# Router gates from a tanh on ScalarE, fewer vector operations for the row places, and the value projection and the prefix at other units

## The chip, the cores and the metric

The kernel runs on one core of one Trainium2 chip. The metric is the device time of one execution in microseconds (us). TensorE is called PE here, VectorE DVE, ScalarE ACT, GpSimd POOL, SyncE SP, as in the profile.

## The reference

The program is one transformer layer over x of shape (8, 512, 256), all in fp32, with a second input ctx of shape (8, 512, 192):

```python
x = x + tanh(g_xattn) * cross_attention(layernorm(x), ctx)      # 4 heads of 64, softmax over 512 keys
z = layernorm(x)
# router: 8 experts, the two best of each token, their probabilities normalised to 1
logits = ln(z) @ router_w.T + router_b
topw, topi = top_k(softmax(logits), 2);  gates = topw / sum(topw)
# each expert: layer norm with its own scale and bias, 256 -> 1024 -> 256 with an exact gelu
x = x + tanh(g_ffn) * sum(gates * expert(z))
```

With two experts left, the second gate is exp(d) / (1 + exp(d)) with d = second logit - first logit (never positive), and the first is 1 / (1 + exp(d)). The same second gate is 0.5 + 0.5 * tanh(d / 2), and first minus second is -tanh(d / 2).

## The kernel before

The kernel is written engine by engine, in one program for each, with semaphores between them. The order on each engine is the order of the code.

**Attention.** Eight batches of 512 tokens are worked off in 16 units each (4 blocks of 128 tokens by 4 heads). In unit u, PE transposes the probabilities of unit u (`turn`), makes the scores of unit u+2 (`scores`) and multiplies the probabilities of unit u-1 with the values (`weigh`). DVE takes the row maximum of the scores (`row_max`, L1535) and splits the turned probabilities into a high and a low fp16 half (L1408, `pT_lo`). ACT takes the exponential (L832) and the high half (L846). At units 5, 9 and 14, and at unit 0 of the next batch, DVE also divides one block of the output by its sums (`normalise`, L1543 and L1545).

**Side steps.** Between these, side steps are sown in: for the next batch (batch b+1) the turned x (`xT0`, `xT1`), keys, queries and values (`k`, `q`, `v0`, `v1`), and for the batch before (b-1) the turned attention output `oT`, the output projection `out`, the turned normalised rows `zT`, the router's `logits`, and the `prefix`, a count by matmuls of how many tokens before this one chose each expert. The table `UNIT_OF` says at which unit each stands. On PE a whole number u means "before `weigh` of unit u", u + 0.5 means "behind it". ACT and DVE do their part of a step at the whole part of that number, at the unit's end. Two PSUM banks (`bank_m`) are used in turn by the steps in the order of the table.

**Routing.** For each batch DVE does a chain of small operations on 32 values a partition: `routing(b, n)` with n = 0 to 4 (the best expert), 5 (mask it), 6 to 10 (second best), 11 (sum of the two one-hot masks for the prefix, and d), 12 to 16 (the gates from ACT's exponential, L1314 to L1326). The table `ROUTE` says in which gap of which unit each n stands. `places` (L1332 to L1342) turns the prefix into row numbers. With these `scatter` on POOL writes each token's normalised row twice into the DRAM rows of its experts, two batches later (`scatter(b-2)` in batch b, from b = 2 on).

**POOL's order in a batch**: `ctx_low`, `residual`, `w1_scale` twice (L668), the low halves of xT, `scale_of_z` (L650 to L658, nine small operations in a chain that give ACT the scales for `normalise_z`, L799 and L802, at units 7 and 8), `w1_low` twice (L663), the low halves of zT (L685), `scale_of_x`, `scatter(b-2)` (L677, eight indirect DMAs). In the last batch `w1_low` and a scatter stand ahead of `scale_of_z`.

**Experts.** After attention come 36 tiles of 256 rows: load the rows, turn them (L1110), `rows_split` on DVE and `rows_high` on ACT (L887), `hidden` on PE, `gelus` on ACT (L898), `split_hidden` on DVE (L1579, L1581), `back` on PE, `finish_rows` on DVE (L1588 to L1607), and an adding scatter by POOL. The first tiles run between the last side steps of batch 7; DVE there does `finish_rows(0)`, `split_hidden(1)`, the routing's n = 12 to 16, `places`, `rows_split(3)`, then `plan_mixed` (L1487 to L1465, the table of tiles), `split_hidden(2)`, `finish_rows(1)`.

## Time and profile before

| | |
|---|---|
| Median of 3 runs | 819.25 us (816.61 to 820.26) |
| The profiled execution | 823.07 us |
| Its span, first to last instruction | 821.3 us |
| Attention (to the last `weigh`) | to about 371 us of the span |
| Busy PE / DVE / ACT / POOL | 715.9 / 620.0 / 438.7 / 375.5 us |
| Granted PE clock, mean | 0.946 of full |

The profiled execution is 3.8 us above the median. A trace row gives the start in us from the span's start, the duration, the engine, the line, the operation, what it writes and reads, how many such instructions are merged, and in brackets how long the engine sat idle just before and who released it. Operations of one engine are pipelined: one may start before the one ahead of it ends, so that the distance of two starts is what an operation takes of its engine. The granted clock is a share of full speed: 1.00 is 2.4 GHz and 0.50 is 1.2 GHz.

### The profile page before, as it was taken

The page shows a single profiled execution, that of the slowest core. Times are in us where ns is not written, and L with a number is a line of the kernel's source. Part 1 is how long each engine was busy: PE and PEld are TensorE (multiplying, and loading weights), DVE is VectorE, ACT ScalarE, POOL GpSimd, SP SyncE. Part 2 cuts the span into 40 slices and gives each one's busy share as a digit, 9 for nine tenths or more (in the row PEclk, how much of TensorE's full clock was granted, in tenths as well). Part 3 has the DMA queues.
Part 4 walks back from the last instruction along what each step waited for, and adds up shares of the span by engine and source line. Part 5 has one row for each costly group of instructions (what it writes and reads, how often), then busy time and mean ns, then how long its engine had stood idle before and what let it go on. Part 6 is the DMA issues. An engine that isn't in the chain of part 4 may idle for free.

```text
span 821.3 us, 22704 instructions
## 1 busy us (share of the span) xinstructions
PE 715.9 (87%) x7172; PEld 589.4 (72%) x7173; DVE 620.0 (75%) x1519; ACT 438.7 (53%) x873; POOL 375.5 (46%) x339
## 2 busy tenths in 40 slices
PE   3699989797979796667688899999999999999993
PEld 1367767676767675445477789988998989999983
DVE  3478988888888989786568877776776777777771
ACT  3388888787878785562644233343333333333330
POOL 4364647868686879525044223331313422233333
PEclk9789999999999999766899999999999999999997
DMA  6524436453636262565435223544365323323322
GB/s 179 143 73 130 130 98 151 128 150 129 154 126 155 98 191 76 170 188 168 142 79 149 46 40 51 156 98 98 43 182 113 58 47 50 51 39 51 51 27 26
DMA packets 68718, 86.89 MB, mean 106 GB/s; under 512 B 7200, under 2 KB 61728, under 8 KB 68448
## 3 DMA queue, kind: packets, MB, share of 16 engines
q1 hardware_dynamic: 55120, 67.63, 29.3%
q0 software_dynamic: 13520, 18.23, 13.1%
q8 instruction: 47, 0.77, 0.4%
q14 instruction: 31, 0.25, 0.1%
HBM read 44.25 MB, written 29.00 MB: 89 GB/s over the span
## 4 chain that ended last, share of the span: by engine, by line
PE 60%; DVE 15%; ACT 7%; issue 6%; DMA 5%; POOL 5%; DVEq 1%; SPq 0%; ACTq 0%; POOLq 0%
PE psum L961 51%; PE psum L1045 4%; PE psum L985 3%; DVE arena L1408 2%; DVE neg_max L1535 2%; POOL expert_rows L677 2%; DMA rows_r<-expert_rows 2%; ACT arena L832 2%; DMA stage<-in_w2T 2%; PE psum L1110 1%; DVE late L1581 1%; DMA acc_rows<-v_y,y_idx 1%; ACT rows_w L802 1%; DVE v_z L1564 1%; DVEq L370 1%
## 5 line engine op out<-in xcount | busy, mean ns | idle before, releaser
L961 PE MATMUL psum<-v_z,w_hi 128*128 128x256 f16 (+1 forms) x1280 | 194.5, 264 | 11.6 <-ACT late L898 6.2
L961 PE MATMUL psum<-arena,late 128*128 x1728 | 197.8, 275 | 7.2 <-DVE v_y L1607 2.7
L898 ACT ACTIVATE late<-psum,b_s 128x256 f32<-128x256 f32 (+1 forms) x320 | 124.3, 451 | 136.7 <-PE psum L961 136.2
L961 PEld LDWEIGHTS psum<-arena,late 128*128 128x128 f16 x1728 | 170.4, 99 | 29.0 <-issue 8.1
L961 PE MATMUL psum<-v_z,w_lo 128*128 128x256 f16 x512 | 140.9, 275 | 0.0
L961 PEld LDWEIGHTS psum<-v_z,w_hi 128*128 x1280 | 120.4, 99 | 26.2 <-issue 13.6
L745 POOL DMA_INDIRECT out<-v_y,y_idx x40 | 63.7, 1594 | 147.7 <-DVE v_y L1607 105.6
L745 POOL DMA_INDIRECT acc_rows<-v_y,y_idx x32 | 51.7, 1615 | 149.9 <-DVE v_y L1607 133.2
L832 ACT ACTIVATE arena<-psum,neg_max 128x512 f32<-128x512 f32 x128 | 88.5, 692 | 28.8 <-DVE neg_max L1535 28.2
L1581 DVE TENSOR_TENSOR late<-late 128x512 f16<-128x512 f32 x144 | 99.3, 693 | 4.7
L1408 DVE TENSOR_TENSOR arena<-psum,arena 128x512 f16<-128x512 f32 x128 | 87.3, 682 | 10.3 <-ACT arena L846 10.3
L1535 DVE TENSOR_REDUCE neg_max<-psum 128x1 f32<-128x512 f32 x128 | 87.2, 681 | 7.3 <-PE psum L961 5.7
L1045 PE MATMUL psum<-ident,arena 128*128 128x128 f32 x512 | 85.8, 293 | 6.6 <-ACT arena L832 6.5
L887 ACT ACTIVATE v_z<-v_z 128x512 f16<-128x512 f32 x36 | 22.7, 630 | 121.4 <-DVE v_z L1564 121.4
L1579 DVE CAST late<-late 128x512 f16<-128x512 f32 x136 | 58.5, 430 | 32.4 <-ACT late L898 27.7
L846 ACT ACTIVATE arena<-psum 128x512 f16<-128x512 f32 x128 | 77.1, 602 | 6.7 <-PE psum L1045 6.5
L961 PE MATMUL psum<-arena 128*128 128x512 f16 x256 | 80.3, 398 | 0.0
L1045 PEld LDWEIGHTS psum<-ident,arena 128*128 128x128 f32 x512 | 60.3, 150 | 10.0 <-ACT arena L832 7.0
L961 PEld LDWEIGHTS psum<-v_y,arena 128*128 128x128 f16 x768 | 33.1, 103 | 38.0 <-DVE arena L1408 25.8
L961 PE MATMUL psum<-v_y,arena 128*128 128x65 f16 x768 | 37.6, 203 | 20.4 <-DVE arena L1408 20.4
L961 PEld LDWEIGHTS psum<-v_z,w_lo 128*128 x512 | 50.7, 99 | 6.4
L1564 DVE TENSOR_SCALAR v_z<-psum,els_s,elb_s 128x256 f32<-128x256 f32 (+1 forms) x80 | 37.4, 512 | 20.7 <-issue 17.4
(229 smaller groups left out, 1169.0 us busy)
## 6 DMA issues: line engine op xcount, KB each, us to landing
arena<-arena SPq DMA_DIRECT2D x96, 128.0 KB, 2.4
rows_r<-expert_rows SPq DMA_DIRECT2D x32, 260.0 KB
stage<-in_w1T SPq DMA_DIRECT2D x16, 512.0 KB
stage<-in_w2T SPq DMA_DIRECT2D x16, 512.0 KB
arena<-in_x SPq DMA_DIRECT2D x8, 512.0 KB, 4.1
late<-in_x SPq DMA_DIRECT2D x8, 512.0 KB, 4.7
acc_rows<-late SPq DMA_DIRECT2D x8, 512.0 KB, 3.1
arena<-in_ctxT SPq DMA_DIRECT2D x8, 384.0 KB, 5.6
```

The source lines that it names most:

```text
L745: pool.indirect_dma_start(to, bass.IndirectOffsetOnAxis(ap=y_idx[par][:, s:s + 1], axis=0), y_out[par][:, s, :], None, compute_op=ALU.add) ...
L832: act.activation(prob[t], bank_s[t], ACT.Exp, bias=neg_max[:, t:t + 1]).then_inc(exp_done, 1)
L846: act.activation(pT_hi[t], bank_t[t], ACT.Copy).then_inc(pT_hi_done, 1)
L898: last = act.activation(hid[:, m, cols], bank_h[m][:, cols], ACT.Gelu, bias=b1_s[:, bass.ds(e * HC + 2 * m + i, 1)], scale=1.0 / W_SCALE)
L961: last = pe.matmul(dst, a, b_, start=start and i == 0, stop=stop and i == len(pairs) - 1)
L985: last = pe.transpose(dst[:, j * P:(j + 1) * P], src[:, j, c * P:(c + 1) * P], ident[:, :])
L1045: last = pe.transpose(bank_t[t][:, k * P:(k + 1) * P], prob[t][:, k * P:(k + 1) * P], ident[:, :])
L1408: v.tensor_tensor(pT_lo[t], bank_t[t], pT_hi[t], ALU.subtract).then_inc(pT_lo_done, 1)
L1535: v.tensor_reduce(neg_max[:, t:t + 1], bank_s[t], AX.X, ALU.max, negate=True).then_inc(max_done, 1)
L1564: last = v.tensor_scalar(z_aff[:, c, s * wide:(s + 1) * wide], bank[:, c * TILE + s * wide:c * TILE + (s + 1) * wide], els_s[:, col], elb_ ...
L1579: v.tensor_copy(h_hi[h][:, cols], hid[:, m, :]).then_inc(h_hi_done, 1)
L1581: v.tensor_tensor(h_lo[h][:, cols], hid[:, m, :], h_hi[h][:, cols], ALU.subtract).then_inc(h_lo_done, 1)
```

## The change

1. **Gates.** `gap` on ACT takes tanh(d/2) in place of exp(d), and ACT itself then writes both gate columns with one Identity (scale and bias tanh(g_ffn)/2) and one Copy (scale -tanh(g_ffn)). DVE's n = 12 to 16 are gone, in the batches and behind the last one. POOL's scatter waits for ACT's columns too. `gap` moves from unit 14 to 15. Two small DVE operations in the setup make the scales.
2. **Places.** The two products and the two sums become one of each, over 64 values in place of 32.
3. **Order.** The value half `v0` moves from 10.5 to 11, `v1` from 11.5 to 13 (behind `logits`), `prefix` from 15.5 to 15, ahead of `weigh` of that unit. The routing chain n = 0 to 11 is spread over units 12 to 14 in pieces of two. The layer norm of x on ACT goes from units 13, 13, 14, 14 to 13, 14, 14, 15.

```diff
-        hot1, hot2 = sb("hot1", [P, NT_TOK, E]), sb("hot2", [P, NT_TOK, E])
+        hots = sb("hots", [P, 2, NT_TOK, E])
+        hot1, hot2 = hots[:, 0, :, :], hots[:, 1, :, :]
...
-                   "zT0": 9.5, "zT1": 10, "v0": 10.5, "v1": 11.5, "logits": 12, "prefix": 15.5}
+                   "zT0": 9.5, "zT1": 10, "v0": 11, "logits": 12, "v1": 13, "prefix": 15}
-        AT = {"ctx_high": 0, "z_norm": (7, 7, 8, 8), "gap": 14, "w1_high": (4, 5), "x_stats": (6, 7, 8, 9), "x_norm": (13, 13, 14, 14),
+        AT = {"ctx_high": 0, "z_norm": (7, 7, 8, 8), "gap": 15, "w1_high": (4, 5), "x_stats": (6, 7, 8, 9), "x_norm": (13, 14, 14, 15),
-        ROUTE = {(12, 3): (0, 1, 2, 3, 4, 5), (13, 0): (6,), (13, 1): (7,), (13, 3): (8, 9, 10, 11), (14, 2): (12,),
-                 (14, 3): (13,), (15, 0): (14,), (15, 1): (15, 16)}
+        ROUTE = {(12, 3): (0, 1, 2, 3), (13, 0): (4, 5), (13, 1): (6, 7), (14, 0): (8, 9), (14, 1): (10, 11)}
...
+                pool.wait_ge(gates_written, b + 1)
...
-                act.activation(top[:, 5, :], top[:, 4, :], ACT.Exp).then_inc(gap_exp, 1)
+                act.activation(top[:, 5, :], top[:, 4, :], ACT.Tanh, scale=0.5).then_inc(gap_tanh, 1)
+                act.wait_ge(gates_done, 1)
+                act.wait_ge(gap_tanh, b + 1)
+                act.activation(rows_w[b % 2][:, :, D + COL_G2], top[:, 5, :], ACT.Identity, bias=gf_half[:, 0:1], scale=gf_half[:, 0:1])
+                act.activation(rows_w[b % 2][:, :, D + COL_DG], top[:, 5, :], ACT.Copy, scale=gf_less[:, 0:1]).then_inc(gates_written, 1)
...
-            CHAIN = 18
+            CHAIN = 13
...
-                elif n == 12:
-                    v.wait_ge(gap_exp, b + 1)
-                    v.tensor_scalar(top[:, 6, :], top[:, 5, :], 1.0, None, ALU.add).then_inc(chain, 1)
-                elif n == 13:
-                    v.wait_ge(chain, c + 11)
-                    v.reciprocal(top[:, 6, :], top[:, 6, :]).then_inc(chain, 1)
-                elif n == 14:
-                    v.wait_ge(chain, c + 12)
-                    v.tensor_scalar(top[:, 6, :], top[:, 6, :], gf[:, 0:1], None, ALU.mult).then_inc(chain, 1)
-                elif n == 15:
-                    v.wait_ge(chain, c + 13)
-                    v.tensor_tensor(rows_w[b % 2][:, :, D + COL_G2], top[:, 6, :], top[:, 5, :], ALU.mult).then_inc(chain, 1)
-                elif n == 16:
-                    v.wait_ge(chain, c + 14)
-                    v.tensor_tensor(rows_w[b % 2][:, :, D + COL_DG], top[:, 6, :], rows_w[b % 2][:, :, D + COL_G2], ALU.subtract)
-                c = b * CHAIN + 14
+                c = b * CHAIN + 10
-                v.tensor_tensor(tmp8[:, :, :], hot1[:, :, :], place[:, :, :], ALU.mult)
-                v.tensor_tensor(tmp8b[:, :, :], hot2[:, :, :], place[:, :, :], ALU.mult).then_inc(chain, 1)
+                v.tensor_tensor(placed[:, :, :, :], hots[:, :, :, :], place[:, :, :].unsqueeze(1).to_broadcast([P, 2, NT_TOK, E]), ALU.mult).then_inc(chain, 1)
-                v.tensor_reduce(slot_f[:, 0, :], tmp8[:, :, :], AX.X, ALU.add).then_inc(chain, 1)
-                v.tensor_reduce(slot_f[:, 1, :], tmp8b[:, :, :], AX.X, ALU.add).then_inc(chain, 1)
-                v.wait_ge(chain, c + 4)
+                v.tensor_reduce(slot_f[:, :, :], placed[:, :, :, :], AX.X, ALU.add).then_inc(chain, 1)
+                v.wait_ge(chain, c + 3)
...
+            v.tensor_scalar(gf_half[:, :], gf[:, :], 0.5, None, ALU.mult)
+            v.tensor_scalar(gf_less[:, :], gf[:, :], -1.0, None, ALU.mult)
...
-            for n in range(12, 17):
-                routing(B - 1, n)
```

Where the instructions stand, for DVE first: batch 1, units 13 and 14 of the program before, from a row maximum on. `neg_max` is the row maximum, `arena<-psum,arena` the low half of the turned probabilities, `top`, `tmp`, `hot` the routing.

```order
L1535 TENSOR_REDUCE neg_max<-psum 128x1
L1278 TENSOR_REDUCE top<-logit 128x4
L1408 TENSOR_TENSOR arena<-psum,arena 128x512
L1280 TENSOR_TENSOR tmp<-logit,top 128x32
L1282 TENSOR_TENSOR tmp<-tmp,code 128x32
L1286 TENSOR_REDUCE top<-tmp 128x4
L1288 TENSOR_TENSOR hot<-code,top 128x32
L1309 TENSOR_TENSOR hot<-hot 128x32
L1310 TENSOR_TENSOR top<-top 128x4
L1535 TENSOR_REDUCE neg_max<-psum 128x1
L1408 TENSOR_TENSOR arena<-psum,arena 128x512
```

The same place of the program now:

```order
L1527 TENSOR_REDUCE neg_max<-psum 128x1
L1295 TENSOR_TENSOR hots<-code,rows_b 128x32
L1308 SCALAR_TENSOR_TENSOR logit<-hots,logit 128x32
L1400 TENSOR_TENSOR arena<-psum,arena 128x512
L1285 TENSOR_REDUCE top<-logit 128x4
L1287 TENSOR_TENSOR tmp<-logit,top 128x32
L1355 SCALAR_TENSOR_TENSOR v_z<-psum,v_z 128x8x64
L1527 TENSOR_REDUCE neg_max<-psum 128x1
L1289 TENSOR_TENSOR tmp<-tmp,code 128x32
L1293 TENSOR_REDUCE top<-tmp 128x4
L1400 TENSOR_TENSOR arena<-psum,arena 128x512
```

The second value half (`v_z`) has come into unit 13 from unit 11, and the end of the routing chain has gone from unit 13 into unit 14.

On DVE, unit 15 of the same batch before, from the low half on (gates, then places):

```order
L1408 TENSOR_TENSOR arena<-psum,arena 128x512
L1323 TENSOR_TENSOR rows_b<-top 128x4
L1326 TENSOR_TENSOR rows_b<-top,rows_b 128x4
L1332 TENSOR_TENSOR place<-psum,base 128x32
L1335 TENSOR_TENSOR base<-psum,base 128x8
L1336 TENSOR_TENSOR tmp<-hot,place 128x32
L1337 TENSOR_TENSOR tmp8b<-hot,place 128x32
L1339 TENSOR_REDUCE slot_f<-tmp 128x4
L1340 TENSOR_REDUCE slot_f<-tmp8b 128x4
L1342 CAST slot_i<-slot_f 128x8
```

and now:

```order
L1400 TENSOR_TENSOR arena<-psum,arena 128x512
L1324 TENSOR_TENSOR place<-psum,base 128x32
L1327 TENSOR_TENSOR base<-psum,base 128x8
L1328 TENSOR_TENSOR placed<-hots,place 128x64
L1330 TENSOR_REDUCE slot_f<-placed 128x8
L1332 CAST slot_i<-slot_f 128x8
```

The gates are gone from DVE and the places are five operations in place of seven.

On ACT behind attention, between the gelus of expert tiles 1 and 2, before (`late` is the hidden layer, `v_z` the rows of a tile):

```order
L911 ACTIVATE late<-late 128x512 x4
L873 ACT_TABLE_LOAD
L873 ACTIVATE top<-top 128x4
L887 ACTIVATE v_z<-v_z 128x512
L370 TENSOR_LOAD tile_expert
L370 ISA x2
L898 ISA
L898 ACT_TABLE_LOAD
L898 ACTIVATE late<-psum,b_s 128x256
```

and now:

```order
L918 ACTIVATE late<-late 128x512 x4
L876 ACTIVATE top<-top 128x4
L879 ACTIVATE rows_w<-top,gf_half 128x4
L880 ACTIVATE rows_w<-top,gf_less 128x4
L894 ACTIVATE v_z<-v_z 128x512
L372 TENSOR_LOAD tile_expert
L372 ISA x2
L905 ISA
L905 ACTIVATE late<-psum,b_s 128x256
```

Both table loads have gone, and two small activations have come; no other table load is added or removed anywhere.

## Rows read from the trace of the kernel before

**Rows 1.** The page, busy time of PE over the span.
```profile
PE 715.9 (87%) x7172; PEld 589.4 (72%) x7173; DVE 620.0 (75%) x1519; ACT 438.7 (53%) x873; POOL 375.5 (46%) x339
```

**Rows 2.** Windows, PE alone: stretch, length, busy (instructions), clock, DMA share, GB/s.
```profile
222.78:224.09 1.31, 1.31 (x18) 1.00 1.15 236
224.09:237.22 13.13, 8.97 (x136) 0.99 0.76 230
...
237.22:240.22 3.00, 3.00 (x23) 0.50 0.00 0
278.24:281.24 3.00, 3.00 (x43) 1.00 0.02 5
```

**Rows 3.** PE in order of time, two waits of that stretch.
```profile
229.60 0.54 PE L961 MATMUL psum<-v_z,arena 128*128 128x65 f16 x12 [1.22 <-DVE arena L1408]
...
237.22 1.09 PE L985 MATMUL psum<-ident,late 128*128 128x128 f32 x4 [1.69 <-DVE late L1545]
```

**Rows 4.** DVE in order of time, same stretch.
```profile
224.93 0.69 DVE L1365 SCALAR_TENSOR_TENSOR v_y<-psum,v_y 128x512 f16<-128x512 f32 x1 [0.56 <-ACT v_y L786]
225.53 0.68 DVE L1535 TENSOR_REDUCE neg_max<-psum 128x1 f32<-128x512 f32 x1
...
232.27 0.23 DVE L1314 TENSOR_SCALAR top<-top 128x4 f32<-128x4 f32 x1
...
232.63 0.68 DVE L1535 TENSOR_REDUCE neg_max<-psum 128x1 f32<-128x512 f32 x1
233.22 0.22 DVE L1320 TENSOR_SCALAR top<-top,gf 128x4 f32<-128x4 f32 x1
233.35 0.69 DVE L1408 TENSOR_TENSOR arena<-psum,arena 128x512 f16<-128x512 f32 x1
233.95 0.16 DVE L1323 TENSOR_TENSOR rows_w<-top 128x4 f32<-128x4 f32 x1
...
234.23 0.18 DVE L1332 TENSOR_TENSOR place<-psum,base 128x32 f32<-128x32 f32 x1
...
236.66 0.42 DVE L1545 TENSOR_TENSOR late<-psum,p_inv 128x256 f32<-128x256 f32 x1
```

**Rows 5.** POOL in order of time, batches 5 and 6, and two in batch 7.
```profile
263.11 1.16 POOL L685 TENSOR_TENSOR late<-rows_r,late 128x512 f16<-128x512 f32 x1 [0.88 <-ACT rows_r L782]
...
286.88 2.27 POOL L685 TENSOR_TENSOR arena<-rows_r,arena 128x512 f16<-128x512 f32 x2
289.23 0.20 POOL L650 TENSOR_TENSOR rs<-mv,minus 128x4 f32<-128x4 f32 x1
...
289.90 1.04 POOL L652 TENSOR_TENSOR rs<-rs,half 128x4 f32<-128x4 f32 x1 [0.18 <-POOL rs L651]
...
293.90 0.20 POOL L658 TENSOR_TENSOR rs<-rs 128x4 f32<-128x4 f32 x1 [0.18 <-POOL rs L657]
...
302.66 1.16 POOL L685 TENSOR_TENSOR late<-rows_r,late 128x512 f16<-128x512 f32 x1 [0.88 <-ACT rows_r L782]
...
336.83 1.96 POOL L652 TENSOR_TENSOR rs<-rs,half 128x4 f32<-128x4 f32 x1 [0.18 <-POOL rs L651]
```

**Rows 6.** ACT in order of time: batch 4, batch 6, batch 7.
```profile
230.93 0.20 ACT L873 ACTIVATE top<-top 128x4 f32<-128x4 f32 x1
...
294.83 1.08 ACT L802 ACTIVATE rows_w<-late,rs 128x256 f32<-128x256 f32 x2
...
342.72 1.09 ACT L802 ACTIVATE rows_b<-late,rs 128x256 f32<-128x256 f32 x2 [2.94 <-POOL rs L658]
```

**Rows 7.** Behind attention in order of time: ACT, then DVE, then PE.
```profile
426.04 1.28 ACT L898 ACT_TABLE_LOAD   x1
...
421.59 0.16 DVE L1314 TENSOR_SCALAR top<-top 128x4 f32<-128x4 f32 x1
...
422.54 0.18 DVE L1332 TENSOR_TENSOR place<-psum,base 128x32 f32<-128x32 f32 x1
...
436.25 0.62 DVE L1607 TENSOR_SCALAR v_y<-v_y,gate 128x256 f32<-128x256 f32 x2
...
437.01 7.09 PE L961 MATMUL psum<-arena,late 128*128 x48 [2.74 <-DVE v_y L1607]
```

More of the change, by code:

```diff
@@ L188, in build @@
         logit, logit2 = sb("logit", [P, NT_TOK, E]), sb("logit2", [P, NT_TOK, E])
-        hot1, hot2 = sb("hot1", [P, NT_TOK, E]), sb("hot2", [P, NT_TOK, E])
+        hots = sb("hots", [P, 2, NT_TOK, E])
+        hot1, hot2 = hots[:, 0, :, :], hots[:, 1, :, :]
+        placed = sb("placed", [P, 2, NT_TOK, E])
+        gf_half, gf_less = sb("gf_half", [P, 1]), sb("gf_less", [P, 1])
         hot16 = sb("hot16", [P, NT_TOK, E], F16)
-        tmp8, tmp8b = sb("tmp8", [P, NT_TOK, E]), sb("tmp8b", [P, NT_TOK, E])
+        tmp8 = sb("tmp8", [P, NT_TOK, E])
         top = sb("top", [P, 8, NT_TOK])
@@ L239, in build @@
         x_bn, z_bn = sem("x_bn"), sem("z_bn")
-        gap_done, gap_exp = sem("gap_done"), sem("gap_exp")
-        rows_ready, rows_sent = sem("rows_ready"), sem("rows_sent")
+        gap_done, gap_tanh = sem("gap_done"), sem("gap_tanh")
+        rows_ready, rows_sent, gates_written = sem("rows_ready"), sem("rows_sent"), sem("gates_written")
         stage_scaled, stage_hi, stage_lo = sem("stage_scaled"), sem("stage_hi"), sem("stage_lo")
@@ L1287, in argmax @@
                 else:
-                    ins = v.tensor_tensor(hot[:, :, :], code[:, :, :], first_of.unsqueeze(2).to_broadcast(OF_TOKENS), ALU.is_equal)
+                    ins = v.tensor_tensor(hot, code[:, :, :], first_of.unsqueeze(2).to_broadcast(OF_TOKENS), ALU.is_equal)
                 ins.then_inc(chain, 1)
@@ L1300, in routing @@
                     v.wait_ge(chain, c + 5)
-                    v.scalar_tensor_tensor(out=logit2[:, :, :], in0=hot1[:, :, :], scalar=FAR_BELOW, in1=logit[:, :, :],
+                    v.scalar_tensor_tensor(out=logit2[:, :, :], in0=hot1, scalar=FAR_BELOW, in1=logit[:, :, :],
                                            op0=ALU.mult, op1=ALU.add).then_inc(masked, 1)
@@ L1308, in routing @@
                     v.wait_ge(chain, c + 10)
-                    v.tensor_tensor(hot16[:, :, :], hot1[:, :, :], hot2[:, :, :], ALU.add).then_inc(gap_done, 1)
+                    v.tensor_tensor(hot16[:, :, :], hot1, hot2, ALU.add).then_inc(gap_done, 1)
                     v.tensor_tensor(top[:, 4, :], top[:, 2, :], top[:, 0, :], ALU.subtract).then_inc(gap_sub, 1)
-                elif n == 12:
-                    v.wait_ge(gap_exp, b + 1)
-                    v.tensor_scalar(top[:, 6, :], top[:, 5, :], 1.0, None, ALU.add).then_inc(chain, 1)
-                elif n == 13:
-                    v.wait_ge(chain, c + 11)
-                    v.reciprocal(top[:, 6, :], top[:, 6, :]).then_inc(chain, 1)
-                elif n == 14:
-                    v.wait_ge(chain, c + 12)
-                    v.tensor_scalar(top[:, 6, :], top[:, 6, :], gf[:, 0:1], None, ALU.mult).then_inc(chain, 1)
-                elif n == 15:
-                    v.wait_ge(chain, c + 13)
-                    v.tensor_tensor(rows_w[b % 2][:, :, D + COL_G2], top[:, 6, :], top[:, 5, :], ALU.mult).then_inc(chain, 1)
-                elif n == 16:
-                    v.wait_ge(chain, c + 14)
-                    v.tensor_tensor(rows_w[b % 2][:, :, D + COL_DG], top[:, 6, :], rows_w[b % 2][:, :, D + COL_G2], ALU.subtract)
             def places(b, step):
-                c = b * CHAIN + 14
+                c = b * CHAIN + 10
                 v.wait_ge(side_mm, step.n + 1)
```

## The prediction

> **What bounds the kernel now.** I read the page's busy times first, then windows over PE, then PE's waits, then the other engines in order of time around them. PE is busy 715.9 of 821.3 us [rows 1], so most of what can be won is where it waits. The windows show it within attention. At the end of a batch (from unit 12 to unit 0 of the next) PE is busy 8.97 of 13.13 us, so 4.16 us are idle; ahead of it, a value half is 1.31 us of PE at full load [rows 2]. PE's rows name who ends the waits: DVE, by the low half (L1408) and at last by the division of the output (L1545), 1.22 and 1.69 us in the two shown [rows 3]. DVE's own rows say why: from the row maximum at 225.53 to the end of the division at 236.66 + 0.42 it goes from one operation to the next, 11.55 us for five units, with the router's small operations between [rows 4]. This stretch comes at the end of batches 1 to 5 with waits like these, and in batch 6 once more.
>
> The clock adds to it. In the 3 us behind the wait of 1.69 us the granted clock is 0.50 (1.2 GHz), a batch later in the same place 1.00 (2.4 GHz) [rows 2]. Three of the five boundaries have the 0.50, those from 155.04, 196.18 and 237.22. From the end of one wait to the next is 278.24 - 237.22 = 41.02 us with such a dip; without one the period is 302.66 - 263.11 = 39.55 us [rows 2, 5]. So a dip costs 1.5 us.
>
> POOL has to be read as well, as it is about to be asked for more speed. From the low half of zT at 263.11 it runs through `scale_of_x`, a scatter, `ctx_low`, `residual`, `w1_scale` and the low halves of xT, which end at 286.88 + 2.27 = 289.15, and `scale_of_z` starts at 289.23: it waited for nobody. Its last operation ends at 293.90 + 0.20 = 294.10 [rows 5], and ACT starts to use it at 294.83 [rows 6]. From there to the next low half of zT at 302.66 it is a path over ACT and PE that the change doesn't touch. So there is a loop through POOL with about 0.08 + 0.65 us of slack (0.73 less some 0.1 for the signal): a batch with a scatter in it can't be shorter than 39.55 - 0.73 = 38.8 us.
>
> **The change part by part.** *DVE's stretch.* The gates leave it: 232.63 - 232.27 = 0.36, 233.35 - 233.22 = 0.13 and 234.23 - 233.95 = 0.28 us [rows 4], together 0.77. Places have two operations less at about 0.13, and two that are twice as long; the trace has none of 64 values in this place, so between 0 and 0.26, and I take 0.13. The value half that comes in costs 225.53 - 224.93 = 0.60 us [rows 4]. The stretch gets 0.3 us shorter. How the routing chain is cut up I cost at nothing: the same operations, now more often with a long one between two that depend on each other, which can only help by a few tenths.
>
> *PE ahead of the stretch.* One value half leaves units 10 to 11, where PE was the bound, and goes into unit 13, where PE sat idle: 1.31 us [rows 2]. DVE's wait of 0.56 us ahead of its value half [rows 4] says that DVE was not what held units 10 and 11, so the stretch starts 1.3 us earlier. Gain per boundary by PE, ACT and DVE alone: 1.3 + 0.3 = 1.6 us. Bounds: 0.3 if PE's part gives nothing, 4.16 if all idle time went.
>
> *Waits that it adds.* On ACT, behind PE's value half in unit 13, an exponential is queued; PE's next transposes wait for that, and DVE's value part stands ahead of the next row maximum. PE reaches the half some 1.3 us earlier than DVE needs it, so I cost it at nothing; without that cover it is up to 0.6 us (the operation itself again) a batch. On PE the prefix now stands ahead of `weigh` and the transposes of the next unit, and it waits for the end of the routing chain; in my count PE stands there for about 1 us, out of the 4.16 that it idles anyhow. On ACT the gates are three operations in place of one, at 0.20 us each [rows 6], and a wait for its own result, some 0.8 us, ahead of an exponential. DVE is at the places then, which covers them; if not, 0.3 us. The trace has no 4-element activation with a scale and a bias from memory.
>
> The Trainium skill, ScalarE: Activation LUTs, section on what ACT_TABLE_LOAD costs, gives an activation with immediates 186 ns plus 0.83 ns per element and about 93 ns more for each pointer operand. The row of 0.20 us agrees with the first; by the page the other two would take about 0.38 and 0.28 us (an estimate from its figures), the three 0.25 us more than by the row. By the row the sum below is 10.0 us, by the page, if nothing covers it at the one boundary that POOL doesn't hold, 9.8.
>
> *POOL takes over.* Without a dip, 39.55 would become 37.95 us. The loop through POOL allows 38.8. So: batch 1 to 2 has no scatter yet (it comes from batch 2 on) and gains 1.6. Of the next four, three had a dip: 41.02 - 38.8 = 2.2 each, 6.6 in all, and a dip that stays would cost only what it adds over POOL's floor, 37.95 + 1.5 - 38.8 = 0.65. The fourth gains 39.55 - 38.8 = 0.75. I take the dips as gone: the last wait gets shorter, and the rest of the idle time is cut in smaller pieces.
>
> *Last batch.* The gain at the end of batch 6 is covered: POOL works from 302.66 on through two scatters to the scales, and ACT has waited 2.94 us for them at 342.72 [rows 5, 6]. I count nothing; without that cover it would be 1.6. One POOL row there takes 1.96 us against 1.04 for the same operation in batch 6 [rows 5], while DVE writes a weight piece: with DVE ahead by another amount this can turn out 1 us better or worse.
>
> *Behind attention.* DVE goes without a real gap from the gates (421.59) over the places (422.54), `plan_mixed` and `finish_rows(1)` to 436.87, and PE waits 2.74 us for that until 437.01 [rows 7]. The gates (0.95) and 0.13 of the places are gone: 1.1 us. The two table loads of ACT, 1.28 us each [rows 7], are no term of their own, as DVE's `plan_mixed` ends last.
>
> *The setup* has two small operations more on DVE, at most 2 x 0.23 us, hidden or not: nothing counted.
>
> **Sum.** 1.6 + 6.6 + 0.75 + 1.1 = 10.0 us. Against its own time: 823.07 - 10.0 = 813.0. The profiled execution is 3.8 us above the median of the runs shown. If the timed runs have the same dips, 819.25 - 10.0 = 809.2. If they have none, the three dips (4.5) can't be won again: 819.25 - 5.5 = 813.7. I take 810.5, nearer to the first, since the dips are a steady pattern in this trace.
>
> **The rivals.** *POOL doesn't bind* (0.15): all five boundaries gain 1.6, the three dips go. For it: 0.08 and 0.65 us are small numbers from one batch. Against: POOL's rows have no idle time ahead of 289.23. 5 x 1.6 + 4.5 + 1.1 = 13.6, so 805.6.
>
> *No dips in the timed runs* (0.12): 813.7, as above.
>
> *The value half jams unit 13* (0.17): DVE waits for PE and ACT there what PE has won before. Each boundary gains 0.3, the dips stay: 5 x 0.3 + 1.1 = 2.6, so 816.6. For it: PE, ACT and DVE are within some tenths of each other in that unit. Against: POOL's floor hides a loss of up to 0.85 in four of the five.
>
> *The prefix holds PE* (0.05), slower: the routing chain now ends in unit 14, ahead of the prefix. Slips it by one unit, 11.55 / 5 = 2.3 us, then `weigh` and the transposes behind it are late by as much: 2.3 - 1.6 = 0.7 lost at five boundaries, 3.5, with dips at the two that had none, 3.0, less 1.1: 824.6. It decides from a slip of over 1.6 us. Against: 1 us of wait is already in my count, and PE had 4.16 idle.
>
> That the change doesn't do what it says is ruled out by the order of the instructions. My forecast has 0.51.
>
> **Range and chances.** From the rival of POOL down to somewhat below it, and up to the jam: 804.5 to 816.5; the forecast's own is 808 to 813.5. What a measurement of this kernel can tell from no change is about 0.5%, 4.1 us: faster is below 815.2. Faster holds the forecast, the first two rivals (0.78), same the jam (0.16 of it), slower the last with some of the jam (0.06).
>
> **What would show it.** The value half in unit 13 with PE busy; the window from unit 12 to the wait at oT some 1.6 us nearer and PE's last wait well below 1.69 us; granted clock 1.00 in the 3 us behind it; zT's low half on POOL every 38.8 us from batch 2 on, and ACT in unit 7 idle until POOL's last scale (that tells POOL's floor from its rival). Behind attention no table load between the gelus, and `finish_rows(1)` 1.1 us nearer to `logits`. It is wrong if DVE waits for ACT in unit 13, if PE waits over 2 us at the prefix, or if dips come at other places, where I have no row for them.

## The result and the profile after

The changed kernel takes 810.29 us, the median of 4 runs (808.5 to 810.81), against 819.75 us for the kernel before on the same chip (4 runs, 816.61 to 824.68): ratio 0.9879, 95% interval 0.9849 to 0.9909, some 9.5 us less. The forecast was 810.5. The profiled execution took 808.5 us with a span of 806.8 (before 823.07 and 821.3): 14.5 us less, more than the 10.0 of the sum. Most of what follows is about where these 14.5 us lie, and which of them are the change's.

The page's busy times of the changed kernel, to be held against [rows 1]:

```profile
PE 709.1 (88%) x7172; PEld 582.9 (72%) x7173; DVE 609.9 (76%) x1465; ACT 439.2 (54%) x887; POOL 376.9 (47%) x339
```

DVE has 54 instructions less and 10 us less of work. PE runs the same 7172 instructions in 6.8 us less; their number and their sizes are as before, and busy time by mean granted clock is nearly the same, 715.9 x 0.946 = 677 and 709.1 x 0.957 = 679. So the 6.8 us are the clock under them.

The low half of zT on POOL (the second of its two pieces) marks each batch at the same point. It answers to the first row of [rows 5]. POOL of the changed kernel in order of time (start, duration, engine, line, operation, idle time before it and who ended that):

```profile
135.03 1.16 POOL L688 TENSOR_TENSOR late<-rows_r,late 128x512 f16<-128x512 f32 x1 [1.65 <-ACT rows_r L785]
137.07 1.16 POOL L688 TENSOR_TENSOR late<-rows_r,late 128x512 f16<-128x512 f32 x1 [0.88 <-ACT rows_r L785]
...
175.99 1.16 POOL L688 TENSOR_TENSOR late<-rows_r,late 128x512 f16<-128x512 f32 x1 [0.88 <-ACT rows_r L785]
...
199.80 2.26 POOL L688 TENSOR_TENSOR arena<-rows_r,arena 128x512 f16<-128x512 f32 x2
202.03 0.19 POOL L652 TENSOR_TENSOR rs<-mv,minus 128x4 f32<-128x4 f32 x1
...
206.70 0.20 POOL L660 TENSOR_TENSOR rs<-rs 128x4 f32<-128x4 f32 x1 [0.18 <-POOL rs L659]
...
214.76 1.16 POOL L688 TENSOR_TENSOR late<-rows_r,late 128x512 f16<-128x512 f32 x1 [0.88 <-ACT rows_r L785]
```

And ACT behind POOL's last scale, which answers to the first long row of [rows 6]:

```profile
205.85 0.20 ACT L802 ACTIVATE rows_w<-tok_f 128x4 f32<-128x4 f32 x1
206.93 1.09 ACT L805 ACTIVATE rows_w<-late,rs 128x256 f32<-128x256 f32 x2 [0.88 <-POOL rs L660]
```

POOL goes from the low half of xT (until 202.06) to `scale_of_z` at 202.03 without a wait, its last scale ends at 206.90, and ACT, which started 294.83 - 294.10 = 0.73 us behind POOL's end in the kernel before, now has nothing to do for 0.88 us and starts 0.03 us behind it. That is the loop through POOL, closed. From one low half of zT to the next it is 214.76 - 175.99 = 38.77 us, where the floor was put at 38.8. The low halves of batches 1 to 6 stand at these times (us from the start), with the steps between them:

```
before  100.49  139.96  181.05  222.10  263.11  302.66    39.47  41.09  41.05  41.01  39.55
after    99.23  137.07  175.99  214.76  253.55  292.31    37.84  38.92  38.77  38.79  38.76
```

PE's waits, in the batch before and at the same division of the output as in [rows 3]:

```profile
184.90 0.17 PE L968 MATMUL psum<-hot,before 128*128 128x8 f16 x1 [0.78 <-DVE hot L1316]
...
187.38 0.66 PE L1052 MATMUL psum<-ident,arena 128*128 128x128 f32 x4 [0.21 <-ACT arena L835]
...
189.35 0.63 PE L992 MATMUL psum<-ident,late 128*128 128x128 f32 x4 [0.89 <-DVE late L1537]
```

The prefix costs PE a wait of 0.78 us (the forecast had about 1 us), and the wait of 1.69 us in front of oT is 0.89 us. Windows over PE alone, as [rows 2] (stretch, length, busy, granted clock, DMA share, GB/s):

```profile
177.04:189.35 12.31, 10.32 (x152) 1.00 0.68 208
189.35:192.35 3.00, 3.00 (x43) 1.00 0.49 179
228.50:231.50 3.00, 3.00 (x43) 1.00 0.31 116
```

The first starts at the same transposes and ends at the same wait at oT as the second of [rows 2], but holds the value half too. With the half, that work took 1.31 + 13.13 = 14.44 us and takes 12.31, and 2.0 us are idle where it had 4.16. Behind it the granted clock is 1.00, which is 2.4 GHz, where [rows 2] had 0.50.

On DVE the value half stands in the stretch with no wait ahead of it, where [rows 4] had 0.56, and the places come with two operations less:

```profile
220.89 0.19 DVE L1287 TENSOR_TENSOR tmp<-logit,top 128x32 f32<-128x32 f32 x1
221.00 0.69 DVE L1355 SCALAR_TENSOR_TENSOR v_y<-psum,v_y 128x512 f16<-128x512 f32 x1
221.60 0.68 DVE L1527 TENSOR_REDUCE neg_max<-psum 128x1 f32<-128x512 f32 x1
...
225.26 0.18 DVE L1324 TENSOR_TENSOR place<-psum,base 128x32 f32<-128x32 f32 x1
225.48 0.17 DVE L1327 TENSOR_TENSOR base<-psum,base 128x8 f32<-128x8 f32 x1
225.56 0.21 DVE L1328 TENSOR_TENSOR placed<-hots,place 128x64 f32<-128x64 f32 x1
225.81 0.22 DVE L1330 TENSOR_REDUCE slot_f<-placed 128x8 f32<-128x64 f32 x1
```

ACT in unit 13 did wait for PE's value half (the row at 220.09 in its own list has 1.15 us of idle time), but the exponentials behind it came in time for DVE. The gates on ACT:

```profile
224.65 0.21 ACT L876 ACTIVATE top<-top 128x4 f32<-128x4 f32 x1
224.95 0.39 ACT L879 ACTIVATE rows_w<-top,gf_half 128x4 f32<-128x4 f32 x1
225.25 0.28 ACT L880 ACTIVATE rows_w<-top,gf_less 128x4 f32<-128x4 f32 x1
225.44 0.67 ACT L835 ACTIVATE arena<-psum,neg_max 128x512 f32<-128x512 f32 x1
```

They take 0.39 us with scale and bias from memory and 0.28 us with the scale alone. By the Trainium skill (ScalarE: Activation LUTs, what ACT_TABLE_LOAD costs) each pointer operand adds some 93 ns; the trace agrees, 0.39 - 0.21 = 0.18 for two and 0.07 for one. ACT's wait for its own result is 224.95 - 224.86 = 0.09 us, and from the tanh to the exponential behind the gates it is 225.44 - 224.65 = 0.79 us. The forecast's "some 0.8 us" fits if it stands for all of this; for the wait alone it would be far too much.

In batch 7 POOL's scales are followed by ACT at

```profile
331.25 1.09 ACT L805 ACTIVATE rows_b<-late,rs 128x256 f32<-128x256 f32 x2 [3.29 <-POOL rs L660]
```

342.72 - 331.25 = 11.5 us nearer than in [rows 6]. Behind attention, ACT, DVE and PE, to be held against [rows 7]:

```profile
412.61 0.63 ACT L894 ACTIVATE v_z<-v_z 128x512 f16<-128x512 f32 x1 [6.58 <-DVE v_z L1556]
413.55 3.02 ACT L905 ACTIVATE late<-psum,b_s 128x256 f32<-128x256 f32 x8 [0.32 <-issue]
...
409.77 0.18 DVE L1324 TENSOR_TENSOR place<-psum,base 128x32 f32<-128x32 f32 x1
...
423.72 0.62 DVE L1599 TENSOR_SCALAR v_y<-v_y,gate 128x256 f32<-128x256 f32 x2
...
424.48 0.28 PE L968 MATMUL psum<-arena,late 128*128 x1 [3.27 <-DVE v_y L1599]
```

No table load stands between the gelus. The wait's end on PE is 437.01 - 424.48 = 12.5 us nearer, the end of the span 14.5.

### The profile page after: what moved, and what is told of

Read it like the earlier page. It is cut to its first block, busy times and chain, and to the rows that moved or that the text cites. A ratio compares the mean times of both kernels' runs of the same rounds, so it can differ in the third digit from the quotient of the medians.

```text
span 806.8 us, 22680 instructions
## 1 busy us (share of the span) xinstructions
PE 709.1 (88%) x7172; PEld 582.9 (72%) x7173; DVE 609.9 (76%) x1465; ACT 439.2 (54%) x887; POOL 376.9 (47%) x339
## 4 chain that ended last, share of the span: by engine, by line
PE 52%; DVE 13%; POOL 11%; ACT 10%; issue 9%; DMA 3%; DVEq 1%; ACTq 0%; SPq 0%; POOLq 0%
PE psum L968 47%; POOL expert_rows L680 3%; PE psum L1052 2%; ACT arena L835 2%; POOL stage L670 2%; DMA stage<-in_w2T 2%; DVE late L1573 1%; ACT arena L849 1%; PE psum L1117 1%; DVE arena L1400 1%; POOL arena L638 1%; DVE neg_max L1527 1%; PE psum L992 1%; DVE v_z L1556 1%; POOL arena L688 1%
## 5 line engine op out<-in xcount | busy, mean ns | idle before, releaser
L748 POOL DMA_INDIRECT acc_rows<-v_y,y_idx x32 | 53.6, 1674 | 147.0 <-DVE v_y L1599 129.9
L1052 PEld LDWEIGHTS psum<-ident,arena 128*128 128x128 f32 x512 | 57.8, 147 | 19.4 <-ACT arena L835 16.0
```

Of the source, the lines that this page charges most:

```text
L748: pool.indirect_dma_start(to, bass.IndirectOffsetOnAxis(ap=y_idx[par][:, s:s + 1], axis=0), y_out[par][:, s, :], None, compute_op=ALU.add) ...
L1052: last = pe.transpose(bank_t[t][:, k * P:(k + 1) * P], prob[t][:, k * P:(k + 1) * P], ident[:, :])
```

## The experiments

Each kernel is the one before or the changed one with the edit shown; ratios are to the kernel before, timed beside it on the same chip. "Steps" are those between the low halves of zT, as in the list above.

**The order alone.** The kernel before, with the changed table of units and a routing table that cuts its 17 pieces in the same way; gates and places as before.

```diff
-"v0": 10.5, "v1": 11.5, "logits": 12, "prefix": 15.5}
+"v0": 11, "logits": 12, "v1": 13, "prefix": 15}
-"x_norm": (13, 13, 14, 14)
+"x_norm": (13, 14, 14, 15)
-ROUTE = {(12, 3): (0, 1, 2, 3, 4, 5), (13, 0): (6,), ...}
+ROUTE = {(12, 3): (0, 1, 2, 3), (13, 0): (4, 5), (13, 1): (6, 7), (14, 0): (8, 9), (14, 1): (10, 11),
+         (14, 3): (12,), (15, 0): (13, 14), (15, 1): (15, 16)}
```

> The order alone: value halves at 11 and 13, prefix at 15, routing spread over units 12 to 14, norm of x spread; gates stay on DVE (n = 12 to 16 in units 14 and 15) and places stay seven operations. Theory (PE, ACT and DVE alone would bring a batch to about 37.8 us, but a batch with a scatter can't be under POOL's 38.8): the stretch starts 1.3 us earlier and is 0.6 us longer, so 0.7 to 0.9 us a boundary, just enough to come down from 39.5 to the floor. Low halves of zT on POOL every 38.8 to 39.0 us from batch 2 on, first period 38.7; nothing behind attention (1.1 us less than the whole change). Total 811 to 814, against 810.3 of the whole change. If POOL were no floor and the parts simply added up, it would be half the gain, about 815.

Measured: 812.64 us (5 runs), ratio 0.9899 (0.9867 to 0.9931). Steps 38.57, 38.90, 38.82, 38.74, 38.69. PE's wait at oT is still about 1.7 us, as the gates still stand on DVE ahead of the division; what is won lies in front of it.

**Gates and places alone.** The changed kernel with the old units and routing pieces.

```diff
-"v0": 11, "logits": 12, "v1": 13, "prefix": 15}
+"v0": 10.5, "v1": 11.5, "logits": 12, "prefix": 15.5}
-"gap": 15
+"gap": 14
-"x_norm": (13, 14, 14, 15)
+"x_norm": (13, 13, 14, 14)
-ROUTE = {(12, 3): (0, 1, 2, 3), (13, 0): (4, 5), ...}
+ROUTE = {(12, 3): (0, 1, 2, 3, 4, 5), (13, 0): (6,), (13, 1): (7,), (13, 3): (8, 9, 10, 11)}
```

> Gates on ACT and the shorter places alone, with the old table of units (values at 10.5 and 11.5, prefix at 15.5, gap in unit 14, routing as before). Theory: the stretch on DVE gets 0.9 us shorter, a batch 38.6, so POOL's floor of 38.8 binds again from batch 2 on: this half alone also gives nearly the whole gain, 810 to 813, unless dips of the clock stay, as PE's waits are not filled here: each that stays adds up to 1.4 us. By simple addition of parts it would be about 815.

Measured: 810.87 us (5 runs), ratio 0.9863 (0.983 to 0.9896). Steps 38.68, 38.95, 38.79, 39.21, 38.79, the fourth with a dip of the clock in it, at about 226.0 to 229.4 us, ahead of the wait at oT. The wait at oT is 1.28 us in the batch before that one. Either part alone has nearly the whole effect: the two ratios cannot be told from the changed kernel's 0.9879.

**The values put back.** The changed kernel with the two value halves where they were.

```diff
-"v0": 11, "logits": 12, "v1": 13, "prefix": 15}
+"v0": 10.5, "v1": 11.5, "logits": 12, "prefix": 15}
```

> The whole change but with the value halves back at 10.5 and 11.5 (ahead of logits). Theory: PE's 1.3 us return to units 10 and 11, the DVE stretch loses the 0.6 us half, so PE, ACT and DVE would allow 38.6 to 38.8 us a batch, at POOL's floor. First period 38.7 against 37.8, others equal to the whole change within 0.2: total 0.5 to 1.5 us more than the whole change, plus up to 1.4 for each dip that comes back behind the longer wait of PE. If the value halves were what made the gain, the periods would go back to 39.5 (and 41.0 with dips).

Measured: 811.83 us (5 runs), ratio 0.9884 (0.9856 to 0.9912). Steps 38.41, 38.95, 38.84, 38.83, 38.83. Only the first step, in which POOL has no scatter, shows the value half: 38.41 against 37.84.

**A lighter POOL, under both orders.** `residual` on POOL adds the bias to 4 of 256 columns only in batches 1 to 5 (the bias of the other columns is left out there); nothing else changes.

```diff
+cols = 4 if 1 <= b <= 5 else D
-pool.tensor_tensor(x2, x2, tanh_bo[:, :]...
+pool.tensor_tensor(x2[:, :, 0:cols], x2[:, :, 0:cols], tanh_bo[:, 0:cols]...
```

On the changed kernel:

> The whole change with POOL's residual for batches 1 to 5 cut to 4 of 256 columns (the bias of the attention output is left out for the other columns of those batches), 2.2 us less on POOL in each batch from 2 to 6. Theory: POOL's loop falls to 36.6 us, and the low halves of zT come every 37.8 to 38.0 us instead of 38.8: 4 x 0.9 = 3.6 us less than the whole change, 806 to 807.5. If POOL is not the floor, nothing changes: 810.

On the kernel before:

> The kernel before with the same cut of POOL's residual in batches 1 to 5 (bias left out for 252 of 256 columns there). Theory: before the change POOL was not the bound of a batch, its slack was 0.7 us without a dip and 2.2 with one, so nothing changes: same as the kernel before within its scatter, periods 39.5, and 41.0 with a dip. If a lighter POOL is worth 3 to 4 us by itself, whatever the rest, it shows here too: 816 to 818.

Measured on the changed kernel: 807.18 us (5 runs), ratio 0.9825 (0.9796 to 0.9854). Steps 37.73, 37.73, 37.79, 38.15, 37.78. POOL now waits for DVE's statistics ahead of its scales, and ACT no longer for POOL:

```profile
199.77 0.20 POOL L653 TENSOR_TENSOR rs<-mv,minus 128x4 f32<-128x4 f32 x1 [0.42 <-DVE mv L1249]
```

On the kernel before: 818.58 us (10 runs), ratio 0.9984 (0.9963 to 1.0005), nothing that can be measured. So the 2.1 us that the edit takes off POOL in each of these batches are worth nothing under the old order, where the steps stay at 39.5, and about 1 us at each of four boundaries in the changed kernel, where they go from 38.8 to 37.8. That is POOL's floor shown, from both sides; and that a lighter POOL speeds up the other engines by itself is ruled out by the old order's 39.5. (The fourth step, 38.15, has no dip of the clock in it. DVE pauses there for issue for 0.28 us behind the places, and PE waits 1.26 us at oT instead of 0.89. The fourth step of two kernels below has the same, 39.05 for the gates and places alone and 38.13 for the early scales.)

Its profile has a second thing to tell. The same order as before, but steps of 39.49, 39.53, 39.49, 39.56 and 39.56: none of the three dips behind the wait at oT, span 816.0 us against 821.3. PE at the wait at oT, and a window over the 3 us behind it:

```profile
232.99 0.63 PE L986 MATMUL psum<-ident,late 128*128 128x128 f32 x4 [1.69 <-DVE late L1546]
```

```profile
232.99:235.99 3.00, 3.00 (x43) 1.00 0.00 0
```

The wait is 1.69 us long as at 237.22 in [rows 3], and the granted clock behind it is 1.00, where [rows 2] had 0.50. The length of this one wait doesn't decide the dip; the kernel before itself has the same wait at 278.24 with a clock of 1.00 behind it [rows 2].

This execution isn't free of dips in the batches: it has one in its first step, ahead of the wait at oT, behind two waits of PE for DVE of 1.23 and 0.83 us:

```profile
110.12:112.54 2.42, 2.42 (x25) 0.50 0.55 190
```

The granted clock is 0.50 from about 109.2 to 112.6 us, and the step is 39.49 us, no longer than the others; PE's wait at oT behind it is 0.77 us instead of 1.69. So what a dip costs depends on where it falls: 1.5 us behind the wait at oT, and nothing here, where PE would have waited for DVE anyway. With the gates and places alone, where PE's waits are shorter, the dip ahead of the wait at oT costs part of that: the wait ends 230.99 - 216.19 = 14.80 us behind the low half of zT instead of 191.66 - 177.40 = 14.26, and the step is 39.21 instead of 38.79.

**Each part alone, with the lighter POOL.** The first two kernels again, with the edit of `residual`, to see whether the parts add up once POOL doesn't bind.

The order alone:

> The order alone, with POOL's residual cut to 4 columns in batches 1 to 5 (bias left out there). With POOL off the path, the parts should show in every batch what they gave at the one boundary without a scatter: 38.6 us a batch, 0.8 more than all together with a light POOL (37.8). If POOL's floor were no floor, the same 38.8 as with the full residual.

Gates and places alone:

> Gates and places alone, with the same cut of POOL's residual. As for the order alone: 38.6 to 38.7 us a batch, plus 1.4 behind each dip of the clock. Both parts alone gain 0.8 to 0.9 of the 39.5, both together 1.7: with a light POOL they add up, under the full one either is enough to reach 38.8.

Measured: order 811.05 us (4 runs), ratio 0.9896 (0.9851 to 0.9942), steps 38.55, 38.81, 38.79, 38.63, 40.12 (a dip in the last, behind the wait at oT); gates and places 812.3 us (5 runs), ratio 0.9916 (0.9872 to 0.996), steps 38.68, 38.72, 38.69, 39.05, 38.68. Without POOL's floor and without a dip, a boundary of the old order takes 39.5 us, each part alone 38.7 in the mean (the fourth step of the gates and places left out), both 37.75. The parts are worth some 0.8 us each and nearly add up, to 1.6 of 39.5 - 37.75 = 1.75. POOL's floor of 38.8 happens to lie just where one part alone gets to, so the second part gains nothing from batch 2 on.

**Table loads back between the gelus.** An exponential of four elements, whose result nobody reads, behind the last gates on ACT.

```diff
 gap(B - 1)
+act.activation(top[:, 7, :], top[:, 4, :], ACT.Exp)
 rows_high(3)
```

> The whole change with one more ACT operation behind the last gap, an Exp of the same 4 elements into an unused row, so that the two table loads between the gelus of tiles 1 and 2 come back. Theory (DVE's plan_mixed ends last there, the loads were no term): both loads back, second gelus start 1.3 us later, PE's finish_rows(1) wait ends at the same distance from logits, total within 0.5 us of the whole change, 810.3. If the removed loads were part of the gain: 1.3 to 2.6 us more, 811.6 to 812.9.

Measured: 809.95 us (4 runs), ratio 0.9886 (0.9865 to 0.9907). ACT, with both loads back, and PE at the wait that ends this part:

```profile
406.89 1.28 ACT L939 ACT_TABLE_LOAD   x1
...
414.36 1.28 ACT L905 ACT_TABLE_LOAD   x1 [0.27 <-issue]
415.66 2.66 ACT L905 ACTIVATE late<-psum,b_s 128x256 f32<-128x256 f32 x7
```

```profile
416.74 0.39 PE L969 MATMUL psum<-v_z,w_hi 128*128 128x256 f16 x2 [0.34 <-ACT late L905]
...
425.34 0.84 PE L969 MATMUL psum<-arena,late 128*128 x6 [2.75 <-DVE v_y L1600]
```

PE waits 0.34 us for the late gelu, and then 2.75 instead of 3.27 us for DVE. From the logits on DVE to the end of that wait it is 425.34 - 403.01 = 22.33 us, in the changed kernel 424.48 - 402.16 = 22.32. The table loads are no term.

**The scales of x into POOL's idle time.** The changed kernel, with x's statistics two units earlier and POOL's `scale_of_x` ahead of the low halves of zT instead of behind them. POOL waits there in any case.

```diff
-"x_stats": (6, 7, 8, 9)
+"x_stats": (4, 5, 6, 7)
+if b + X_AHEAD < B:
+    scale_of_x(b + X_AHEAD)
 for step in steps_of(b):
     if step.kind == "zT":
         turned_low(step)
-if b + X_AHEAD < B:
-    scale_of_x(b + X_AHEAD)
```

> The whole change, and POOL does scale_of_x ahead of the low halves of zT, where it sits idle for 1.65 us in each batch, with the x statistics on DVE moved from units 6 to 9 to units 4 to 7 so that they are there in time. Nothing is left out. Theory: some 2.2 us leave POOL's loop, it falls to 36.6 us, and PE, ACT and DVE set 37.8 us as with the light POOL: 3.5 to 3.9 us less than the whole change, 806.5 to 807. If the statistics come too late or crowd DVE in units 4 to 7, PE waits there: less gain, 808 to 810.

Measured: 806.56 us (5 runs), ratio 0.9833 (0.9811 to 0.9854). Low halves of zT at 98.54, 136.37, 174.25, 212.10, 250.23, 288.09. POOL in the same stretch as shown above:

```profile
199.38 0.19 POOL L652 TENSOR_TENSOR rs<-mv,minus 128x4 f32<-128x4 f32 x1
...
210.16 0.20 POOL L634 TENSOR_TENSOR rs<-rs 128x4 f32<-128x4 f32 x1 [0.18 <-POOL rs L633]
210.31 1.16 POOL L688 TENSOR_TENSOR late<-rows_r,late 128x512 f16<-128x512 f32 x1
212.10 1.15 POOL L688 TENSOR_TENSOR late<-rows_r,late 128x512 f16<-128x512 f32 x1 [0.63 <-ACT rows_r L785]
```

The steps are 37.83 to 38.13 us, what the lighter POOL gave, with all of the work done. The rows of x's scales fill what was idle time ahead of the first low half (1.65 us in the changed kernel, nothing here), and z's scales start 199.38 - 174.25 = 25.13 us behind the low half instead of 202.03 - 175.99 = 26.04. POOL has room again: ahead of `ctx_low` it waits 1.56 us for ACT, and ACT no longer waits for its scales in unit 7.

**Half of the scatter behind the scales, in the last batch.** The kernel of the last experiment; in batch 7 POOL sends one half of the second scatter ahead of z's scales and the other behind them.

```diff
-def scatter(b):
+def scatter(b, parts=(0, 1)):
-    pool.wait_ge(rows_sent, rows_sent_by(b))
+    pool.wait_ge(rows_sent, rows_sent_by(b) + parts[0] * NT_TOK * 16)
-    for k in range(2):
+    for k in parts:
 ...
-    scatter(b - 2)
+    scatter(b - 2, (0,))
 ...
     scale_of_z(b - 1)
+    if final:
+        scatter(b - 2, (1,))
```

> As the one with the early scale_of_x, and in the last batch half of the scatter (four indirect DMAs, 5.1 us) goes behind scale_of_z, into the 7.7 us in which POOL waits for the turned z. Nothing is left out. Theory: POOL's chain to the scales of the last batch gets up to 5 us shorter, the statistics on DVE are next at about 4 us, and ACT's normalisation of z with all behind it comes 3 to 4 us earlier, of which the loads of w2 in the last units take back some: 1.5 to 3.5 us less than e7, 803 to 805.5. If the w2 loads (3.7 us each through two buffers) already set the last units: no change to e7.

Measured: 803.33 us (5 runs, 800.52 to 805.28), ratio 0.9802 (0.9781 to 0.9823), the fastest of all. POOL's scales in batch 7 and ACT behind them:

```profile
317.88 0.19 POOL L652 TENSOR_TENSOR rs<-mv,minus 128x4 f32<-128x4 f32 x1 [0.56 <-DVE mv L1250]
...
320.55 1.07 POOL L657 TENSOR_SCALAR rs<-rs 128x4 f32<-128x4 f32 x1 [0.20 <-POOL rs L656]
...
323.01 0.91 POOL L659 TENSOR_TENSOR rs<-rs 128x4 f32<-128x4 f32 x1 [0.18 <-POOL rs L658]
324.09 0.20 POOL L660 TENSOR_TENSOR rs<-rs 128x4 f32<-128x4 f32 x1 [0.18 <-POOL rs L659]
```

```profile
324.33 1.09 ACT L807 ACTIVATE rows_b<-late,rs 128x256 f32<-128x256 f32 x2 [0.90 <-POOL rs L660]
```

From the low half of zT to the last scale's end it is 324.29 - 288.94 = 35.35 us against 331.21 - 292.31 = 38.90 in the changed kernel, and against 328.56 - 288.09 = 40.47 in the one that this edit starts from, in which one indirect DMA (2.01 us for 0.96) and one of the scale's rows (1.28 for 0.23) were stretched. POOL now waits for DVE ahead of the scales, ACT 0.90 us for POOL instead of 3.29 in the changed kernel.

## Why the prediction was right, and where it was not

**POOL's floor: right.** It was read as 39.55 - 0.73 = 38.8 us from slacks of 0.08 and 0.65 us in one batch; the four steps behind the first are 38.76 to 38.92. The row at 206.93 shows ACT idle until POOL's last scale, and the lighter POOL gains 3.1 us on the changed kernel (807.18 against 810.29; the intervals of the two ratios just overlap, so the steps are the sharper evidence) and nothing that can be measured on the one before. The rival in which POOL doesn't bind would have had steps of 37.9: these are seen only where POOL's work is less or is moved.

**The first boundary: right in size.** 39.47 - 37.84 = 1.63 us against 1.6. Its two parts were cut as 1.3 for PE and 0.3 for DVE; by the experiments, the order gives 39.47 - 38.57 = 0.90 and gates with places 39.47 - 38.68 = 0.79. That fits the forecast's own figures better if the 0.60 us of the value half on DVE are taken off PE's part, where they belong: 1.3 - 0.6 = 0.7 for the order, 0.77 + 0.13 = 0.9 for gates and places. Of the order's share the value halves are 0.57 by the experiment that puts them back. The rest, 38.68 - 38.41 = 0.27, comes from the prefix, the pieces of the routing chain, the layer norm of x and the place of `gap`, which the forecast had at nothing; no run tells these apart. With the lighter POOL both parts together are worth 1.75.

**The five steps together: right in the profile.** 302.66 - 100.49 = 202.17 us are 292.31 - 99.23 = 193.08 now: 9.1 us, against 1.6 + 6.6 + 0.75 = 8.95.

**The dips: gone from the five boundaries in the profile, but no fixed property of the old order.** The sum took three dips as steady, as one trace had three. The lighter POOL under the old order had none behind the wait at oT in its profile, and its span was 816.0; its timed runs can't be told from those of the kernel before. Of the ten other profiles, the changed kernel's among them, one has such a dip behind this wait at the first five boundaries (the order alone with the lighter POOL, at 265.4). The forecast said that it is wrong if dips come at other places. The changed kernel has one behind the low half of batch 6, the sixth boundary, 5 us behind the wait at oT, and the kernel before has one there too, from about 319 us on, directly behind that wait:

```profile
310.69:313.20 2.51, 2.51 (x13) 0.50 0.00 0
```

No cost of it can be read, since ACT waits 3.29 us for POOL's scales later in that batch.

So of the 14.5 us between the two profiled executions, 3 x 1.5 = 4.5 us are those of an execution with three dips. The forecast set 809.2 with dips and 813.7 without, and took 810.5 between them; the median came out at 810.29. Where dips fall in the timed runs can't be read, since these have no trace, but each has its mean granted clock. In 32 timed runs of the kernel before, beside the experiments, it goes from 0.943 to 0.955, and the time falls as it rises: the six runs at 0.943 and 0.945 took 822.5 to 824.1 us, the four at 0.955 took 814.5 to 820.8. One dip, 3.4 us at 0.50, is 0.002 of that mean. So the clock that is lost does change from run to run, by as much as several dips; whether they are those at the boundaries isn't settled. That the median fell within 0.2 us of the forecast is luck in part: the choice between 809.2 and 813.7 had one trace to rest on, the last batch gave what the sum had at nothing, and behind attention it gave less. Nor does the shorter wait at oT explain that the changed kernel has none at these five boundaries: with the order alone the wait is still about 1.7 us, and none of its first five boundaries has a dip either. By the forecast's figures a step at the floor hides 38.8 - 37.95 = 0.85 us of a dip's 1.5, and 0.65 would be left. No profile has a dip behind the wait at oT in a step at the floor; the nearest is the fourth step of the gates and places alone, with the dip ahead of the wait, 0.42 us above its neighbours.

**The value half in unit 13: right.** No wait on DVE ahead of it, 1.15 us on ACT that reached nobody. Putting it back costs 38.41 - 37.84 = 0.57 us in the first step and nothing from batch 2 on.

**The prefix: right.** PE waits 0.78 us there, part of the 2.0 us that it still idles in the window.

**The last batch: counted as nothing, gave 1.1.** From the low half of zT to the end of POOL's scales it was 342.69 - 302.66 = 40.03 us and is 38.90. The forecast had named the place and a size of 1 us either way. Two of POOL's small rows were stretched before: 1.96 for 1.04 in [rows 5], and another of 0.95 where 0.20 is usual, together 1.67 us. After, the stretched ones are at

```profile
325.77 0.34 POOL L652 TENSOR_TENSOR rs<-mv,minus 128x4 f32<-128x4 f32 x1
...
327.81 0.63 POOL L655 TENSOR_TENSOR rs<-rs 128x4 f32<-128x4 f32 x1 [0.18 <-POOL rs L654]
```

0.34 for 0.20 and 0.63 for 0.20, 0.57 us. The difference is 1.10, the gain 1.13. DVE's weight pieces in the same time:

```profile
324.76 1.29 DVE L1427 SCALAR_TENSOR_TENSOR arena<-stage,arena 128x1024 f16<-128x1024 f32 x1
...
327.17 1.21 DVE L1427 SCALAR_TENSOR_TENSOR arena<-stage,arena 128x1024 f16<-128x1024 f32 x1
```

They end at 326.05 and 328.38, and the stretched POOL rows at 326.11 and 328.44, 0.06 us behind each. So POOL's small operation ends just behind DVE's piece, and what it costs hangs on how much of the piece is left.

**Behind attention: the term of 1.1 us was too large, 0.7.** From the logits on DVE to the end of PE's wait it was 437.01 - 413.99 = 23.02 us and is 424.48 - 402.16 = 22.32. The gates and an operation of the places did leave DVE: the places came 422.54 - 413.99 = 8.55 us behind the logits and come 409.77 - 402.16 = 7.61 behind them, which is 0.94 of the 1.1. Behind that point 0.24 us are lost again, both in `rows_split(3)`: DVE's pause for issue ahead of it is 0.83 us where it was 0.69, and its wait for ACT's high half of these rows 0.62 where it was 0.54, which makes 0.22. That the table loads are no term was right, by the experiment.

**What the sum left out.** The other parts of 14.5: 100.49 - 99.23 = 1.26 us lie ahead of the first boundary, and the old order with the lighter POOL has its low half at 99.35 too, the changed one with the lighter POOL at 99.95, so they aren't the change's. 14.5 - 12.5 = 2.0 us lie behind the last wait, where both run the same matmuls; the window over PE of the 60 us there has a granted clock of 0.94 before and of 1.00 after (one fence each, before first):

```profile
420.00:480.00 60.00, 52.38 (x444) 0.94 0.43 95
```

```profile
407.00:467.00 60.00, 51.27 (x474) 1.00 0.41 95
```

The 0.94 is two stretches at 0.50, from 438 and from 469 us on. The kernels with the values put back and with the early scales have two such stretches there as well, so this too is of the execution and not of the order.

All together: 1.3 (start) + 9.1 (five steps) + 1.1 (last batch) + 0.3 (from the scales to the logits) + 0.7 (behind attention) + 2.0 (clock) = 14.5. Take away what another execution of the kernel before would not have had, the start, the later clock and in part the dips, and the rest is in keeping with the 9.5 us between the medians.

## What to carry to other kernels

Before a stretch is made shorter, look for the loop that comes next: one engine whose chain closes from batch to batch puts a floor under the step, and two edits of equal worth then bring no more than one. The share of the whole span hides it: POOL is busy 47% of the span, but 31.62 of the 38.77 us of the step shown, and from the low half of zT to its last scale it never waits for another engine. Its idle time in another part of the batch is where the next gain is: here moving four small operations and half a scatter brought some 6 to 7 us more than the change, against some 9 for the change itself. And a sum made against one profiled execution has to name what in that execution comes and goes.

## What the runs showed of the hardware

- The clock dips behind the wait at oT don't hang on the order of the work alone: three in the profile of the kernel before, none in the same order with a lighter POOL, with waits of the same length. The kernel before was profiled in one execution, so whether POOL's work or chance makes the difference is open.
- A dip costs what PE's waits don't cover: 1.5 us of the step behind the wait at oT (41.02 against 39.55), and less where it falls ahead of that wait, in the stretch in which PE waits for DVE: nothing in the old order with the lighter POOL (a step of 39.49 with a clock of 0.50 from 109.2 to 112.6 us), 0.4 with the gates and places alone.
- A small operation on POOL, of 4 elements per partition, takes 0.20 to 0.23 us (a power 1.04), but one that starts within DVE's weight piece of 1.2 to 1.3 us ends only behind it. In the changed kernel it is 0.06 us behind the piece's end, twice; in the kernel of the split scatter the rows of 1.07 and 0.91 us end at 321.62 and 323.92, DVE's pieces at 321.53 and 323.86. Over the twelve profiles there are 15 such rows, and they end 0.05 to 0.13 us behind the piece. The one power that starts within a piece, the 1.96 us of [rows 5], ends 0.92 us behind it. No run took the pieces away, so this is a coincidence seen in every case and not a test.
- An activation of four elements takes 0.21 us with immediates, 0.28 with a scale from memory and 0.39 with scale and bias, and the next one that depends on it starts 0.09 us behind its end.
- A tanh between gelus brings no ACT_TABLE_LOAD, an exponential brings two of 1.28 us.
